# GpSimd's splits of the expert biases and output weights, moved to the sixteen half steps ahead of the last head

## What was changed

The eight bias pieces stood in the half steps 8, 10, ... 22, and the eight pieces of the output weights in the half steps 6 to 9 and 15 to 18 of head 3. Now the sixteen stand one by one in the half steps 124 to 139, the last sixteen of head 6, each behind that half step's cast and what else GpSimd does there.

```diff
@@ -43,6 +43,7 @@
 HALVES = [(0, 314, 626), (626, 938, N)]
 STEPS = NH * 2 * T
 AHEAD = 34
+BEFORE_END = STEPS - 2 * T - 16
 TURN = 15
 LAG = 3
 DEEP = 4
@@ -730,12 +731,10 @@
                     clear_stack(h + 2, 0)
                 if i in (0, 1, 2):
                     clear_biases(i)
-                if 8 <= i < 24 and i % 2 == 0:
-                    split_biases((i - 8) // 2)
-                if h == 3 and 6 <= j < 10:
-                    split_output_weights(j - 6)
-                if h == 3 and 15 <= j < 19:
-                    split_output_weights(j - 11)
+                if BEFORE_END <= i < BEFORE_END + 8:
+                    split_biases(i - BEFORE_END)
+                if BEFORE_END + 8 <= i < BEFORE_END + 16:
+                    split_output_weights(i - BEFORE_END - 8)
 
             pool.wait_ge(s_av, STEPS)
             pool.memset(earlier[:, :], 1.0).then_inc(s_rconst, 1)
```

## The computation

```python
q = (x @ Wq + bq).reshape(B, S, NH, dh)
k = (x @ Wk + bk).reshape(B, S, NH, dh)
v = (x @ Wv + bv).reshape(B, S, NH, dh)
scores = jnp.einsum('bqhd,bkhd->bhqk', q, k) / jnp.sqrt(jnp.float32(dh))
attn = jax.nn.softmax(scores, axis=-1)
ctx = jnp.einsum('bhqk,bkhd->bqhd', attn, v).reshape(B, S, D)
sa = ctx @ Wo + bo
x = _layernorm(x + sa, g1, beta1)
...
h = jax.nn.gelu(jnp.einsum('td,edh->teh', t, W1) + b1, approximate=False)
y = jnp.einsum('teh,ehd->ted', h, W2) + b2
```

## Baseline

| what | value |
|---|---|
| median of 3 runs | 1061.61 us (1061.26 to 1063.68) |
| the profiled execution: its own time, its span | 1064.31 us, 1062.3 us |
| PE (TensorE) busy | 934.7 us, 88% |
| DVE (VectorE) busy | 729.5 us, 69% |
| ACT (ScalarE) busy | 400.7 us, 38% |
| POOL (GpSimd) busy | 364.7 us, 34% |
| chain that ended last | PE 70%, DVE 17%, ACT 5%, POOL 3%, issue 3% |

### One profiled run, no edit

The page is one execution under the profiler, slowest core; times in us unless marked ns, Lnnn a source line. Parts: engine busy times, 40 slices in busy tenths (PEclk is TensorE's granted clock), DMA queues, the critical chain, the costliest instruction groups (busy, mean ns, idle before and its releaser), DMA issues.

```text
span 1062.3 us, 14830 instructions
## 1 busy us (share of the span) xinstructions
PE 934.7 (88%) x5037; PEld 738.9 (70%) x5037; DVE 729.5 (69%) x1298; ACT 400.7 (38%) x726; POOL 364.7 (34%) x411
## 2 busy tenths in 40 slices
PE   2979999999999999799788899897898989976993
PEld 1735565566888887688667888786887868774771
DVE  7466887876126658722566897988988956762687
ACT  2201011011121220411556776776777646114550
POOL 4420000000310015043103884668557576105562
PEclk9989999999899999899999998999999999956996
DMA  7210000000110002449910033030330050614450
GB/s 242 80 39 1 1 1 0 1 1 1 40 40 1 1 1 80 147 131 304 296 26 3 8 81 80 15 81 9 80 86 9 7 184 13 264 69 128 136 154 17
DMA packets 24419, 75.80 MB, mean 71 GB/s; under 512 B 5326, under 2 KB 5494, under 8 KB 22053
## 3 DMA queue, kind: packets, MB, share of 16 engines
q1 hardware_dynamic: 19076, 61.10, 17.9%
q0 software_dynamic: 4080, 11.48, 3.6%
q10 hardware_dynamic: 1200, 2.40, 1.0%
HBM read 51.75 MB, written 22.62 MB: 70 GB/s over the span
## 4 chain that ended last, share of the span: by engine, by line
PE 70%; DVE 17%; ACT 5%; issue 3%; POOL 3%; DMA 1%; DVEq 0%; POOLq 0%; SPq 0%; ACTq 0%
PE psum L824 11%; PE psum L894 10%; PE psum L835 8%; PE psum L953 6%; PE psum L910 4%; PE psum L1001 4%; PE psum L1022 3%; PE psum L1044 3%; PE psum L1023 3%; PE psum L1002 3%; DVE pr_l L1809 3%; PE psum L1040 3%; DVE piece_neg L1748 3%; PE psum L1169 2%; PE psum L1182 2%
## 5 line engine op out<-in xcount | busy, mean ns | idle before, releaser
L686 POOL CAST pr_h<-pr 128x626 fp32r<-128x626 f32 (+3 forms) x160 | 147.4, 929 | 154.1 <-ACT pr L1337 151.4
L1748 DVE TENSOR_REDUCE piece_neg<-psum 128x1 f32<-128x626 f32 (+3 forms) x160 | 127.7, 805 | 45.4 <-PE psum L1002 44.5
L1809 DVE TENSOR_TENSOR pr_l<-pr,pr_h 128x626 fp32r<-128x626 f32 (+3 forms) x160 | 148.4, 932 | 13.4 <-POOL pr_h L686 13.0
L1337 ACT ACTIVATE pr<-psum 128x626 f32<-128x626 f32 (+3 forms) x160 | 111.0, 694 | 98.3 <-PE psum L1023 97.1
L1581 DVE TENSOR_SCALAR hot_src<-iota,edge_t 125x1280 bf16<-125x1280 f16 x177 | 100.8, 570 | 36.4 <-PE psum L894 19.1
L1240 ACT ACTIVATE psum<-psum,piece_neg 128x626 f32<-128x626 f32 (+3 forms) x160 | 120.3, 752 | 9.1 <-DVE piece_neg L1748 8.1
L894 PE MATMUL psum<-hot_src,hot_dst 125*128 125x512 bf16 x531 | 112.2, 354 | 8.6 <-DVE hot_dst L1583 8.6
L704 POOL CAST w_h<-stage 128x2048 fp32r<-128x2048 f32 x8 | 15.5, 1934 | 280.4 <-PE psum L824 227.1
L894 PEld LDWEIGHTS psum<-hot_src,hot_dst 125*128 125x128 bf16 x531 | 40.7, 99 | 76.6 <-DVE hot_dst L1583 50.5
L1044 PE MATMUL psum<-pr_l,val 128*64 128x314 f32 (+3 forms) x320 | 74.5, 314 | 15.1 <-DVE pr_l L1809 14.5
L1040 PE MATMUL psum<-pr_h,val 128*128 128x314 f32 (+3 forms) x320 | 74.5, 314 | 3.7 <-ACT sums L1224 3.7
(11 more groups left out here) (357 smaller groups left out, 2227.7 us busy)
## 6 DMA issues: line engine op xcount, KB each, us to landing
stage<-in_w_all SPq DMA_DIRECT2D x10, 1024.0 KB, 4.8
qk_dram<-big SPq DMA_DIRECT2D x32, 320.0 KB, 4.5
experts<-in_w_experts SPq DMA_DIRECT2D x8, 1024.0 KB, 9.3
big<-qk_dram SPq DMA_DIRECT2D x20, 320.0 KB, 8.1
stack_x<-qk_dram SPq DMA_DIRECT2D x12, 320.0 KB, 7.4
big<-qk_dram SPq DMA_DIRECT2D x5, 640.0 KB, 4.8
acc<-in_x SPq DMA_DIRECT2D x9, 256.0 KB, 4.6
x_dram<-acc SPq DMA_DIRECT2D x9, 256.0 KB
```

What stands on the lines that cost most here:

```text
L686: pool.tensor_copy(pr_h[0:r, i % DEEP, 0:w], pr[0:r, i % DEEP, 0:w]).then_inc(s_phi, 1)
L1337: act.activation(pr[0:r, i % DEEP, 0:w], o_[0:r, at0:at1], ACT.Exp).then_inc(drained["S"], 1)
L1748: dve.tensor_reduce(piece_neg[0:rows(a), h % 2, a, c:c + 1], o_[0:rows(a), at0:at1], AX.X, ALU.max, negate=True) \
L1809: dve.tensor_tensor(pr_l[0:r, i % DEEP, 0:w], pr[0:r, i % DEEP, 0:w], pr_h[0:r, i % DEEP, 0:w].bitcast(F32), ALU.subtract).then_inc(s_plo, 1)
```

## Measured

Run time went up by 0.88%.

| | before | after |
|---|---|---|
| median of 5 runs | 1061.85 us (1061.26 to 1063.68) | 1070.17 us (1068.19 to 1076.14) |
| ratio, with its 95% interval | | 1.0088 [1.0054, 1.0122] |
| the profiled execution: own time, span | 1064.31, 1062.3 us | 1069.41, 1067.4 us |

What follows compares the result with a forecast made beforehand. GpSimd was taken to become the bound at the end of head 6, its idle time there too small for the pieces: 1061.6 + 11.5 - 2.5 = 1070.6 us; predicted 1070.5 us, range 1065 to 1076.

Steps and rivals of the forecast that it cites:

- The room at the new place: Last sixteen half steps of head 6: GpSimd has about 10.7 us idle, too little for 22 us of pieces.
- the +11.5 us: End of head 6: GpSimd becomes the bound as the pieces don't fit its idle time, adding 11 to 12 us.
- The time given back at the old places: Heads 0 and 3, where the pieces stood before: clearing them gives 2.5 us back together.
- The lag that can't be carried into the last head: Before the first projection: the last piece must be done, so GpSimd's lag can't pass into head 7; no size given.
- The sums' chain falling behind: At the turn, where TensorE already waits 1.20 us: the row sums' chain falls behind the pieces too; no added size.
- The other side: End of head 6: pieces shrink, GpSimd keeps up, 2.5 us gain remains, 1059 us; faster by over 0.3% given 0.05.
- their fastest rows: The pieces' shortest profiled times, 0.6 to 1.3 us each, which they might reach once VectorE waits.

Runs made afterwards that it cites:

- the spread pieces: The kernel before the change with its sixteen pieces moved to one in every sixth half step, 20 to 110: 1061.23 us, ratio to before 0.9994.

## Looking back

### Why the prediction held, and where its sum did not

The forecast was 1070.5 us, from 1061.6 + 11.5 - 2.5; 1070.17 us was measured. The mechanism was right: sixteen pieces of GpSimd crowded into sixteen half steps (a half step is one tile of 128 keys for one half of the queries, 20 to a head) make GpSimd, a third busy over the span, the engine that sets the pace there. Both terms of the sum were too small, the loss by about 6 us and what was given back by 4 to 6 us, and they cancelled. That the time came out within 0.4 us of the forecast is luck.

**Main cause, as forecast.** The slowdown comes from GpSimd's work in the last sixteen half steps of head 6, the last but one. The pieces take 20.7 us there, and only 3.9 us of idle time could be used for them, so the stretch grew from 29.95 to 44.98 us, with GpSimd busy for 43.0 of them. With all pieces left out the kernel took 1055.17 us (ratio to before 0.9924, interval 0.9896 to 0.9953), so they cost about 8 us at their old places and about 17.4 us at the new one, either within 3 to 5 us. The two traces, read by ScalarE's activation that ends each half of a head, give 17.2 us at the new place on their own.

**The room at the new place: the term that was mis-sized.** The prediction took 10.7 us of idle time for these half steps, by scaling the 13.2 us of a 36 us stretch that begins 17 us earlier. The sixteen half steps themselves had 29.95 - 24.07 = 5.9 us, as the cast of each half step is joined there by the row sums' last steps and two casts of the context. So the +11.5 us should have been about 22 - 5.9 = 16, and 2 us more were lost behind them, in the restart in the last head. A window that ran exactly from the first piece's half step to the deadline would have shown it before the change was made. The same sum holds in another place: with the pieces as crowded but 20 half steps earlier they took 22.5 us, GpSimd's idle time there was 12.5 us, and the stretch grew by 10.3 us (1065.61 us for the kernel).

**The time given back at the old places: mis-sized too.** The prediction expected 2.5 us back, from TensorE's idle time in a window of head 3. Stretches compared at the same clock gave 1.7 us in heads 0 and 1 and 4.3 us in heads 3 and 4, 6.1 us; the kernel without pieces says about 8. The cost of head 3's weights lay partly in the next head's first half steps, outside that window. The two profiles alone would mislead the other way: the changed kernel is 11.8 us ahead at half step 119, but 1.75 of these were there at half step 9, when the first piece had only just begun, and 3.95 come from two stretches at a clock of 0.79 in the profile before.

**The lag that can't be carried into the last head: right, but without a time of its own.** TensorE waited 2.79 us for the last piece, and GpSimd was then more than 5 us behind ScalarE. With the pieces in the new place and the projection started five half steps later, the loss by the traces was 13.4 instead of 17.2 us (1067.53 us for the kernel, a ratio to before of 1.0059 instead of 1.0088, with overlapping intervals). So about 4 us of the loss hang on the deadline, the restart among them, and the rest on the crowding. With only the weights' pieces at the end of head 6, the loss was 0.7 us up to the last tile of that head and 7.4 us behind it: there nearly all of it was paid at the deadline.

**The sums' chain falling behind: right, and the way the lag reached TensorE.** The prediction named TensorE's wait at the turn of the shifts (a matmul on what GpSimd has just made of the row sums); that one stayed, 1.20 us before and 1.12 us after. What grew is ScalarE's wait for GpSimd's last steps of the row sums, from 0.95 and 1.28 us to 4.92 and 3.81 us: these steps stand behind the bias pieces, and ScalarE starts its next probabilities only behind its waits for them, once at 843.85 us after 838.11 us. With only the weights' pieces late, which stand behind these steps, the two waits were 0.96 and 1.29 us. The chain adds no term to the sum, since GpSimd had hardly any idle time all the while; it is one way by which GpSimd's lag held up the others ahead of the deadline.

**TensorE's clock: a by-product.** The granted clock was 0.50, the 1.2 GHz level, in two stretches of 16 and 9 us around the waits; in the 13 us just before the first, TensorE had been idle for 3.86 us. With extra matmuls that kept it at 1.00 outside one stretch of 8 us, the kernel took 1068.92 us, and the half steps around the head's end only 2.0 us less than in the change: 2.1 more ahead of the last head and 4.1 less in its first half. Ahead of the last head GpSimd was full and the time no shorter at the higher clock, so the lower clock did not set the pace there; it stretched the restart in the last head. How much the extra matmuls themselves cost is not shown.

**The other side did not come.** The strongest way to a faster kernel was that the pieces shrink to their fastest rows and GpSimd keeps up within the three half steps of lag. They shrank, from 23.2 to 20.7 us in all, which is far above the 5.9 us of room.

### What to carry to other kernels

An engine that is a third busy over the span can be 80% busy in the stretch where work is to be put: read its idle time in exactly the half steps between the new place and the deadline, and subtract it from the work, before asking what the old place gives back. Ask also which other engines wait for that engine between the two points, since its lag reaches them there: here ScalarE for the row sums (waits of 4.92 and 3.81 us), and TensorE for the last piece. Work that has to be done by a certain step should end some steps ahead of it: with TensorE's wait five half steps later, about 4 of the 17.2 us came back in the traces. Compare profiles by marks of the same step, and set aside stretches whose granted clock differs.

### What the runs showed of the hardware

- In the changed kernel GpSimd's cast of a half step took 0.71 us in its median and up to 1.94 us; next to the pieces many casts took 1.16 to 1.29 us. VectorE's subtraction, which reads two tensors from SBUF, took between 0.79 and 1.88 us for nearly the same shape. The Trainium skill, in "SBUF — State Buffer", section "Who interferes with whom", says that a VectorE instruction with two SBUF inputs contends with a GpSimd instruction that reads SBUF; the two-sided spread here fits that, and no run took it apart. It is a possible reason why even the spread pieces cost about 7.4 us while GpSimd had idle time.
- With the same order of instructions up to half step 119, the profile of the changed kernel had TensorE's clock at 1.00 throughout heads 1 to 4, and the one with the extra matmuls, which come later, had 0.61, 0.79 and 0.79 in three stretches of 8 us, each at the end of a head. A half of a head with such a stretch took 1.4 to 2.6 us longer by the marks. Of 27 executions of the kernel before, the slowest took 1066.37 us at a mean granted clock of 0.952, the fastest 1058.37 us at 0.959; how much of that spread lies in such stretches is not shown.
